# Ternary weight digits by a subtraction of bit patterns and a rounded tanh in an eight-core feed-forward kernel

## The chip, the cores and the metric

The kernel runs on all 8 cores of one Trainium2 chip. Every core computes its own 256 rows with the same program and the same weights, and no core sends anything to another. The metric is device time in microseconds (us) of the slowest core, as the median of several runs.

Engines carry the profile's short names: PE is TensorE, DVE is VectorE, ACT is ScalarE, POOL is GpSimd and SP is SyncE. Each works through its own instructions in the order of the program and waits at semaphores that the others raise.

## What is computed

Each core has 4 of the 32 batch items: 256 rows of 512 values. A row is first transformed by the 64x64 matrix of its item, plus a bias, then goes through a feed-forward layer whose weights are made ternary in groups of 64, and the result is added to the input.

```python
def _ternary_weight(w, group_size):          # group_size 64
    wb = w.astype(jnp.bfloat16)
    wg = wb.reshape(-1, group_size)
    scale = jnp.clip(jnp.mean(jnp.abs(wg), axis=-1, keepdims=True), 1e-08, None)
    q = jnp.clip(jnp.round(wg / scale), -1.0, 1.0)
    qs = (q * scale).reshape(w.shape).astype(w.dtype)
    return w + jax.lax.stop_gradient(qs - w)

y   = einsum('bct,bcd->bdt', x, cond_weights[item]) + bias   # 32 x 64 x 512
h   = square(relu(einsum('bsd,hd->bsh', y, ternary(W_fc))))   # hidden 2048
hn  = h * rsqrt(mean(h*h, axis=-1) + eps)
out = x + einsum('bsh,dh->bsd', hn, ternary(W_proj))
```

A digit q is 0 where |w| is at most half of the group's mean magnitude, and otherwise the sign of w.

## The kernel before

The weights come in as one long float32 array that DMAs on POOL's queue cast to bf16, into `w_raw`. It is cut into chunks, `CHUNKS`, numbered c = 0, 1, 2 and so on. W_fc has four quads of 2048 columns (4 tiles of 512 hidden units each). Quad 0 is cut into chunks 0, 1 and 2 (512, 512 and 1024 columns), quad 1 into chunks 3 and 4 (1024 each), quads 2 and 3 are whole (chunks 5 and 6, 2048 columns). W_proj's four quads are chunks 7 to 10, whole. There are 11 chunks.

A chunk goes through these steps:

- `absolute(c)`, DVE: the magnitude, bitwise and with 0x7FFF, into `w_abs` (2 buffers).
- `means(c)`, PE: four matmuls with `block_mean` give half of each group's mean in `mean_ps`. There is one such buffer, so `means(c)` waits until `half(c-1)` has read it.
- `half(c)`, DVE: reads `mean_ps` and writes `w_half` in bf16.
- `sign(c)`, ACT: sign of `w_raw` into `w_tern` (4 buffers). It waits for the chunk's DMA alone, and for `widened(c-4)`.
- `mask(c)`, DVE: `w_abs` > `w_half`. `ternary(c)`, DVE: sign times mask. `scale(c)`, DVE: times `w_half`, in bf16.
- `widen(c)`, ACT: a copy of the chunk as fp32r into `wt`, from where PE loads it. Chunk 10 is handled tile by tile: tiles 0 and 2 are widened on ACT (L342), tiles 1 and 3 are written as fp32r by DVE (L512).

PE then uses the chunk. `first_product(c)` multiplies y with a W_fc chunk into `z_ps`: 8 matmuls for each 128 hidden units (4 tiles, and y stands as `y_hi` + `y_lo`), 32 for a whole quad. When a quad q is complete, ACT runs `relu(q)`, `square(q)` (gives `h`) and `high(q)` (gives `h_hi`), DVE runs `low(q)` (gives `h_lo`), and PE runs `squares(q)` (the sum of h*h, `gram_ps`). `projection(c)` multiplies `h_hi` and `h_lo` of quad q with W_proj's chunk q into `acc_ps`, 16 matmuls. At the end DVE forms the norm and the sum with x (L529), row block by row block, and SP stores it.

The order on every engine is written out by hand. On DVE a step of the later stage reads `absolute(c+1)`, `mask(c)`, `ternary(c)`, `scale(c)`, `half(c+1)`, with a `low` in between. On ACT it reads `widen(c)`, `sign(c+2)`, with the relu, square and high of a quad in between. On PE it reads `means(c+2)`, then the product of chunk c (`means(5)`, `first_product(3)`; `means(10)`, `projection(8)`). `idle(n)` are matmuls on zeros that nothing uses: 14 at the start, 4 ahead of `first_product(0)`, 2 ahead of `means(4)`.

Of the kernel before, what the change touches and what calls it, by code (L numbers as in the profile page):

```python
# [5 lines left out]

# [24 lines left out]

CHUNKS = [
# [5 lines left out]
    ("fc", 2, 0, 4),  # L38
    ("fc", 3, 0, 4),
# [7 lines left out]
QUAD = 2048  # L47


def width(c):  # L50

    _, _, a, b = CHUNKS[c]
    return (b - a) * P
# [11 lines left out]
def build_adaln_ffn(nc, small, x, w_all, out):  # L65
# [10 lines left out]
    with ExitStack() as ctx:  # L76
# [9 lines left out]
        A_BUFS, M_BUFS, G_BUFS, W_BUFS = 2, 2, 4, 5  # L86
# [3 lines left out]
        w_mask = sb("w_mask", [P, M_BUFS, QUAD], BF16)  # L90
        w_tern = sb("w_tern", [P, G_BUFS, QUAD], BF16)
        w_half = sb("w_half", [P, NC, 512], BF16)
        wt = sb("wt", [P, W_BUFS, QUAD], F32R)
# [35 lines left out]
        ones8 = sb("ones8", [N_SUBJ, P], F32)  # L129

# [29 lines left out]
        sign_ready = sem("sign_ready")  # L160
        mask_ready = sem("mask_ready")
        tern_ready = sem("tern_ready")
        scaled = sem("scaled")
        widened = sem("widened")
        last_tern = sem("last_tern")
        last_final = sem("last_final")
# [12 lines left out]
        LAST = NC - 1  # L179

# [10 lines left out]
        def half_of(c):  # L191
            n = width(c)
            return w_half[:, c, 0:n].unsqueeze(1).to_broadcast([P, TILES, n])
# [50 lines left out]
        def _(act):  # L244
            def sign(c):
                act.wait_ge(w_in[c], 16)
                if c >= G_BUFS:
                    act.wait_ge(widened, c - G_BUFS + 1)
                nc.scalar.activation(part(w_tern, c), raw(c), ACT.Sign).then_inc(sign_ready, 1)  # L249

            def widen(c):
                act.wait_ge(scaled, c + 1)
                wait_wt_free(act, c)
                nc.scalar.copy(final_of(c), part(w_tern, c)).then_inc(widened, 1)  # L254
# [18 lines left out]
            act.wait_ge(dve_consts, 2)  # L273
            nc.scalar.copy(ones8_r[:, :], ones8[:, :]).then_inc(ones_ready, 1)
# [16 lines left out]
            sign(0)  # L291
            sign(1)
# [5 lines left out]
            widen(0)  # L298
            sign(2)

            widen(1)
            sign(3)

            widen(2)
            sign(4)

            widen(3)
            sign(5)

            widen(4)  # L310
            relu(0)
            square(0)
            sign(6)

            widen(5)
            sign(7)
            high(0)
            relu(1)

            widen(6)  # L320
            sign(8)
# [3 lines left out]
            widen(7)  # L325
            sign(9)
            relu(2)
            square(2)

            widen(8)  # L330
            sign(10)
            high(2)

            widen(9)
            relu(3)
            square(3)
            high(3)

            for j in (0, 2):
                act.wait_ge(scaled, LAST + 1 + j // 2)  # L340
                cols = slice(j * 512, (j + 1) * 512)
                nc.scalar.copy(final_of(LAST)[:, cols], part(w_tern, LAST)[:, cols]).then_inc(widened, 1)  # L342

        @block.vector
        def _(dve):
            def absolute(c):
                dve.wait_ge(w_in[c], 16)
                if c >= A_BUFS:
                    dve.wait_ge(mean_mm, c - A_BUFS + 1)
                    dve.wait_ge(mask_ready, c - A_BUFS + 1)  # L350
                nc.vector.tensor_scalar(part(w_abs, c).bitcast(I16), raw(c).bitcast(I16), 0x7FFF, None,  # L351
                                        ALU.bitwise_and).then_inc(abs_ready, 1)

            def half(c):
# [3 lines left out]
                                        ALU.max).then_inc(half_ready, 1)  # L358

            def mask(c):  # L360
                dve.wait_ge(half_ready, c + 1)
                dve.wait_ge(abs_ready, c + 1)
                if c >= M_BUFS:
                    dve.wait_ge(tern_ready, c - M_BUFS + 1)
                nc.vector.tensor_tensor(tiled(part(w_mask, c)), tiled(part(w_abs, c)), half_of(c),  # L365
                                        ALU.is_gt).then_inc(mask_ready, 1)

            def ternary(c):
                dve.wait_ge(mask_ready, c + 1)
                dve.wait_ge(sign_ready, c + 1)  # L370
                t = part(w_tern, c)
                nc.vector.tensor_tensor(t, t, part(w_mask, c), ALU.mult).then_inc(tern_ready, 1)  # L372
# [60 lines left out]
            half(0)  # L433
            absolute(1)
            mask(0)
            ternary(0)
            scale(0)
            half(1)
            y_low(0)
            y_low(1)  # L440
            mask(1)
            absolute(2)
            ternary(1)
            scale(1)
            half(2)

            mask(2)
            ternary(2)
            absolute(3)
            scale(2)  # L450
            half(3)

            absolute(4)
            mask(3)
            ternary(3)
            scale(3)
            half(4)

            absolute(5)
            mask(4)  # L460
            ternary(4)
            scale(4)
            half(5)

            absolute(6)
            mask(5)
            ternary(5)
            scale(5)
            half(6)

            absolute(7)
            mask(6)
            ternary(6)
            scale(6)
            half(7)

            absolute(8)
            mask(7)
            ternary(7)
            low(0)  # L480
            scale(7)
            half(8)

            absolute(9)
            mask(8)
            ternary(8)
            low(1)
            scale(8)
            half(9)

            absolute(10)
            mask(9)
            ternary(9)
            scale(9)
            half(10)
            low(2)

            mask(10)
            for j in range(4):
                cols = slice(j * 512, (j + 1) * 512)  # L500
                t = part(w_tern, LAST)[:, cols]
                if j == 0:
                    dve.wait_ge(mask_ready, LAST + 1)
                    dve.wait_ge(sign_ready, LAST + 1)
                if j == 3:
                    low(3)
                nc.vector.tensor_tensor(t, t, part(w_mask, LAST)[:, cols], ALU.mult).then_inc(last_tern, 1)
                dve.wait_ge(last_tern, j + 1)
                if j % 2 == 0:
                    nc.vector.tensor_tensor(t, t, w_half[:, LAST, :], ALU.mult).then_inc(scaled, 1)  # L510
                else:
                    nc.vector.tensor_tensor(final_of(LAST)[:, cols], t, w_half[:, LAST, :],  # L512
                                            ALU.mult).then_inc(last_final, 1)
# [19 lines left out]
        def _(pe):  # L533
# [10 lines left out]
            def first_product(c):  # L544

                _, q, a, b = CHUNKS[c]
                pe.wait_ge(widened, c + 1)
# [37 lines left out]
            def projection(c):  # L585
                pe.wait_ge(widened, c + 1)
# [51 lines left out]
            squares(0)  # L638

            means(7)  # L640
            first_product(5)

            means(8)
            first_product(6)
            squares(1)

            means(9)
            projection(7)

            means(10)  # L650
# [81 lines left out]
```

## Time and profile before

| | |
|---|---|
| median of 3 runs | 67.65 us (66.96 to 67.72) |
| profiled execution, its own time | 67.91 us |
| its span, first to last instruction, slowest core (core 7) | 66.1 us |
| spans of the other cores | 64.8 to 65.4 us |
| granted TensorE clock, core 7 / the others | 0.971 / 0.987 to 1.000 |
| busy, share of core 7's span | PE 86%, DVE 83%, ACT 70%, POOL 11% |
| PE, DVE and ACT instructions | 340, 90, 48 |

The page and all rows are of core 7 of the profiled execution. A row gives start and duration in us from the start of the span. Matmuls are pipelined, so that one starts before the one ahead of it has ended. "Idle before" is the time in which the engine did nothing ahead of an instruction, with what ended it.

### The profile page before, as it was taken

The page shows a single profiled execution, that of the slowest core. Times are in us where ns is not written, and L with a number is a line of the kernel's source. Part 1 is how long each engine was busy: PE and PEld are TensorE (multiplying, and loading weights), DVE is VectorE, ACT ScalarE, POOL GpSimd, SP SyncE. Part 2 cuts the span into 40 slices and gives each one's busy share as a digit, 9 for nine tenths or more (in the row PEclk, how much of TensorE's full clock was granted, in tenths as well). Part 3 has the DMA queues.
Part 4 walks back from the last instruction along what each step waited for, and adds up shares of the span by engine and source line. Part 5 has one row for each costly group of instructions (what it writes and reads, how often), then busy time and mean ns, then how long its engine had stood idle before and what let it go on. Part 6 is the DMA issues. An engine that isn't in the chain of part 4 may idle for free.

```text
span 66.1 us, 941 instructions; the slowest of 8 cores (64.8 to 66.1 us)
## 1 busy us (share of the span) xinstructions
PE 56.7 (86%) x340; PEld 44.2 (67%) x340; DVE 54.7 (83%) x90; ACT 46.4 (70%) x48; POOL 7.4 (11%) x19
## 2 busy tenths in 40 slices
PE   2996669999379798999998899999999999999800
PEld 1341576497249394995993899878488988998400
DVE  4579376896999999999999999999999999952350
ACT  5456256919094999999999999999999998300000
POOL 3999700000000000000000000000000000004000
PEclk9999998559999999999999999999999999999998
DMA  0899999999999999999300000000000000000034
GB/s 0 236 177 136 146 160 150 176 166 159 173 154 136 156 186 173 166 173 166 60 0 0 0 10 0 0 0 0 0 0 0 5 0 0 0 10 0 0 139 178
DMA packets 2309, 5.61 MB, mean 85 GB/s; under 512 B 256, under 2 KB 512, under 8 KB 2304
## 3 DMA queue, kind: packets, MB, share of 16 engines
q0 software_dynamic: 1584, 4.20, 42.0%
q1 hardware_dynamic: 720, 1.35, 7.3%
q8 instruction: 3, 0.05, 0.3%
q14 instruction: 2, 0.02, 0.1%
HBM read 9.21 MB, written 0.52 MB: 147 GB/s over the span
## 4 chain that ended last, share of the span: by engine, by line
PE 49%; ACT 13%; DMA 11%; DVE 11%; issue 10%; DVEq 1%; ACTq 0%; POOLq 0%
PE acc_ps L578 22%; DMA w_raw<-w_all 11%; PE z_ps L555 8%; PE gram_ps L566 8%; ACT w_tern L249 6%; PE mean_ps L540 6%; ACT wt L254 4%; DVE w_mask L365 3%; PE acc_ps L593 3%; DVE w_tern L372 2%; PE z_ps L605 2%; ACT z_relu L260 2%; ACT h_hi L270 1%; DVE w_abs L351 1%; PE z_ps L600 1%
## 5 line engine op out<-in xcount | busy, mean ns | idle before, releaser
L555 PE MATMUL z_ps<-y_hi,wt 128*128 128x256 f32 x64 | 17.3, 307 | 0.5 <-ACT wt L254 0.5
L254 ACT CAST wt<-w_tern 128x2048 fp32r<-128x2048 bf16 (+2 forms) x10 | 13.9, 1386 | 4.4 <-DVE w_tern L377 4.3
L249 ACT ACTIVATE w_tern<-w_raw 128x2048 bf16<-128x2048 bf16 (+2 forms) x11 | 15.9, 1442 | 1.2 <-DMA w_raw<-w_all 1.2
L555 PE MATMUL z_ps<-y_lo,wt 128*128 128x256 f32 x64 | 16.0, 288 | 0.0
L555 PEld LDWEIGHTS z_ps<-y_hi,wt 128*128 128x128 f32 x64 | 12.7, 199 | 2.0 <-ACT wt L254 1.5
L578 PE MATMUL acc_ps<-wt,h_hi 128*128 128x512 f32 x32 | 13.0, 405 | 0.0
L555 PEld LDWEIGHTS z_ps<-y_lo,wt 128*128 128x128 f32 x64 | 12.6, 198 | 0.1
L578 PE MATMUL acc_ps<-wt,h_lo 128*128 128x512 f32 x32 | 12.5, 390 | 0.0
L540 PE MATMUL mean_ps<-w_abs,block_mean 128*128 128x512 bf16 (+2 forms) x44 | 9.0, 331 | 3.4 <-DVE w_abs L351 3.3
L365 DVE TENSOR_TENSOR w_mask<-w_abs,w_half 128x2048 bf16<-128x2048 bf16 (+2 forms) x11 | 10.2, 929 | 0.0
L372 DVE TENSOR_TENSOR w_tern<-w_tern,w_mask 128x2048 bf16<-128x2048 bf16 (+2 forms) x10 | 9.0, 905 | 0.3
L377 DVE TENSOR_TENSOR w_tern<-w_tern,w_half 128x2048 bf16<-128x2048 bf16 (+2 forms) x10 | 9.0, 904 | 0.2
L540 PEld LDWEIGHTS mean_ps<-w_abs,block_mean 128*128 128x128 bf16 x44 | 3.5, 100 | 7.2 <-DVE w_abs L351 4.1
L593 PE MATMUL acc_ps<-warm 128*128 128x512 bf16 x20 | 7.2, 522 | 1.2 <-DVE warm L385 1.2
L566 PE MATMUL gram_ps<-h 128*128 128x128 f32 x64 | 7.8, 275 | 0.0
L566 PEld LDWEIGHTS gram_ps<-h 128*128 128x128 f32 x64 | 7.6, 192 | 0.2
L357 DVE TENSOR_SCALAR w_half<-mean_ps 128x512 bf16<-128x512 f32 (+2 forms) x11 | 6.0, 541 | 1.8 <-PE mean_ps L540 1.6
L578 PEld LDWEIGHTS acc_ps<-wt,h_hi 128*128 128x128 f32 x32 | 6.0, 188 | 1.6 <-ACT wt L254 0.3
L351 DVE TENSOR_SCALAR w_abs<-w_raw 128x2048 int16<-128x2048 int16 (+2 forms) x11 | 6.0, 542 | 1.3 <-DMA w_raw<-w_all 1.2
L578 PEld LDWEIGHTS acc_ps<-wt,h_lo 128*128 128x128 f32 x32 | 6.0, 188 | 1.2
L241 POOL TENSOR_TENSOR rinv<-ms_eps,minus_half 128x2 f32<-128x2 f32 x1 | 0.7, 717 | 52.4 <-DVE ms_eps L522 52.4
L230 POOL DMA_DIRECT2D w_raw<-w_all x11 | 6.1, 559 | 0.8 <-POOLq L709 0.8
(48 smaller groups left out, 47.2 us busy)
## 6 DMA issues: line engine op xcount, KB each, us to landing
w_raw<-w_all POOLq DMA_DIRECT2D x6, 512.0 KB, 19.8
w_raw<-w_all POOLq DMA_DIRECT2D x3, 256.0 KB, 9.4
x_sb<-x SPq DMA_DIRECT2D x2, 256.0 KB, 5.0
out<-x_sb SPq DMA_DIRECT2D x2, 256.0 KB, 2.1
small_sb<-small SPq DMA_DIRECT2D x1, 291.0 KB, 3.0
w_raw<-w_all POOLq DMA_DIRECT2D x2, 128.0 KB, 7.2
```

The lines of the kernel that those rows point to most:

```text
L230: pool.dma_start(raw(c), w_all[P * first_column(c):P * (first_column(c) + columns(c))] .rearrange("(p n) -> p n", p=P)).then_inc(w_in[c], 16)
L249: nc.scalar.activation(part(w_tern, c), raw(c), ACT.Sign).then_inc(sign_ready, 1)
L254: nc.scalar.copy(final_of(c), part(w_tern, c)).then_inc(widened, 1)
L351: nc.vector.tensor_scalar(part(w_abs, c).bitcast(I16), raw(c).bitcast(I16), 0x7FFF, None, ALU.bitwise_and).then_inc(abs_ready, 1)
L365: nc.vector.tensor_tensor(tiled(part(w_mask, c)), tiled(part(w_abs, c)), half_of(c), ALU.is_gt).then_inc(mask_ready, 1)
L372: nc.vector.tensor_tensor(t, t, part(w_mask, c), ALU.mult).then_inc(tern_ready, 1)
L377: nc.vector.tensor_tensor(t, t, half_of(c), ALU.mult).then_inc(scaled, 1)
L540: mm = nc.tensor.matmul(mean_ps[:, 0:n], block_mean[:, :], tiled(part(w_abs, c))[:, t, :], start=(t == 0), stop=(t == TILES - 1))
L555: mm = nc.tensor.matmul(z_ps[:, q % 2, j * ROWS:(j + 1) * ROWS], fc_stationary(q, j, t), y[:, t, :], start=(t == 0 and y is y_hi), stop=(t ...
L566: mm = nc.tensor.matmul(gram_ps[:, m, :], of_rows, of_rows, start=(q == 0 and j == 0 and m == 0), stop=(q == NQ - 1 and j == 3 and m == MT ...
L578: mm = nc.tensor.matmul(acc_ps[:, m, :], h_part[:, q, j, rows], tiled(final_of(c))[:, j, :], start=(q == 0 and j == 0 and h_part is h_hi), ...
L593: nc.tensor.matmul(warm_ps, warm[:, 0:P], warm[:, :], start=True, stop=True)
```

## The change

The digits are formed in another way. `half(c)` gets a second instruction on DVE: the bit pattern of `w_half`, read as int16, minus the constant `LEVEL`, into `w_off` (2 buffers). `difference(c)`, DVE, subtracts `w_off` from the bit pattern of `w_raw`, as int16, into `w_diff` (2 buffers). `digit(c)`, ACT, reads `w_diff` as bf16, takes a tanh of it with a large scale, and writes it as int16, rounded: -1, 0 or 1, into `w_tern`. `sign`, `mask` and `ternary` are gone. A tanh on 128 ones at the start of ACT's program has the table loaded.

`scale(c)` multiplies the digits (int16) with `w_half` (bf16). For the chunks in `DIRECT` (0, 1, 4, 6, 8) it writes fp32r into `wt` itself, and ACT does not widen them. For W_proj's chunks it does three tiles in bf16, which ACT widens (1536 columns), and DVE writes the fourth as fp32r.

Quads 2 and 3 of W_fc are two chunks each, so there are 13 chunks: 0 to 8 of W_fc (chunks 2 to 8 have 1024 columns) and 9 to 12 of W_proj. `wait_final(c)` waits for the counters that say that chunk c lies in `wt`.

The orders on DVE, ACT and PE are written anew. The diff, cut to its core:

```diff
-    ("fc", 2, 0, 4),
-    ("fc", 3, 0, 4),
+    ("fc", 2, 0, 2),
+    ("fc", 2, 2, 4),
+    ("fc", 3, 0, 2),
+    ("fc", 3, 2, 4),
...
+DIRECT = (0, 1, 4, 6, 8)
+FC_CHUNKS = 9
...
-            def sign(c):
-                act.wait_ge(w_in[c], 16)
+            def digit(c):
+                act.wait_ge(diff_ready, c + 1)
                 if c >= G_BUFS:
-                    act.wait_ge(widened, c - G_BUFS + 1)
-                nc.scalar.activation(part(w_tern, c), raw(c), ACT.Sign).then_inc(sign_ready, 1)
+                    wait_final(act, c - G_BUFS)
+                nc.scalar.activation(part(w_tern, c).bitcast(I16), part(w_diff, c).bitcast(BF16), ACT.Tanh,
+                                     scale=DIGIT_SCALE).then_inc(digit_ready, 1)
...
+                nc.vector.tensor_scalar(w_off[:, c % D_BUFS, 0:n], w_half[:, c, 0:n].bitcast(I16), LEVEL, None,
+                                        ALU.subtract).then_inc(off_ready, 1)
...
+            def difference(c):
+                dve.wait_ge(off_ready, c + 1)
+                if c >= D_BUFS:
+                    dve.wait_ge(digit_ready, c - D_BUFS + 1)
+                n = width(c)
+                nc.vector.tensor_tensor(tiled(part(w_diff, c)), tiled(raw(c)).bitcast(I16),
+                                        w_off[:, c % D_BUFS, 0:n].unsqueeze(1).to_broadcast([P, TILES, n]),
+                                        ALU.subtract).then_inc(diff_ready, 1)
             def scale(c):
-                dve.wait_ge(tern_ready, c + 1)
-                t = tiled(part(w_tern, c))
-                nc.vector.tensor_tensor(t, t, half_of(c), ALU.mult).then_inc(scaled, 1)
+                dve.wait_ge(digit_ready, c + 1)
+                digits = tiled(part(w_tern, c).bitcast(I16))
+                if c in DIRECT:
+                    nc.vector.tensor_tensor(tiled(final_of(c)), digits, half_of(c), ALU.mult
+                                            ).then_inc(direct_ready, 1)
+                    return
+                n = tiles_to_widen(c)
+                nc.vector.tensor_tensor(tiled(part(w_tern, c))[:, 0:n, :], digits[:, 0:n, :], half_of(c, n),
+                                        ALU.mult).then_inc(scaled, 1)
+                if n < TILES:
+                    wait_wt_free(dve, c)
+                    nc.vector.tensor_tensor(tiled(final_of(c))[:, n, :], digits[:, n, :], w_half[:, c, :],
+                                            ALU.mult).then_inc(direct_ready, 1)
...
             means(1)
-            idle(4)
+            means(2)
+            idle(3)
             first_product(0)
-            means(2)
             first_product(1)
             means(3)
-            idle(2)
...
+            means(12)
+            projection(10)
+
+            projection(11)
             squares(3)
...
+            projection(12)
```

On DVE the stretch that prepares the second W_proj chunk reads, before (chunk 8's `absolute` to chunk 9's `half` of the old numbering, where `absolute` is L351, `mask` L365, `ternary` L372, `low` L382, `scale` L377 and `half` L357):

```order
L351 TENSOR_SCALAR w_abs<-w_raw 128x2048
L365 TENSOR_TENSOR w_mask<-w_abs,w_half 128x2048
L372 TENSOR_TENSOR w_tern<-w_tern,w_mask 128x2048
L382 TENSOR_TENSOR h_lo<-h,h_hi 128x1024
L377 TENSOR_TENSOR w_tern<-w_tern,w_half 128x2048
L357 TENSOR_SCALAR w_half<-mean_ps 128x512
```

And now (`half` is L389 and L394, `scale` L414 and L418, `low` L424, `difference` L402, `absolute` L383):

```order
L389 TENSOR_SCALAR w_half<-mean_ps 128x512
L394 TENSOR_SCALAR w_off<-w_half 128x512
L414 TENSOR_TENSOR w_tern<-w_tern,w_half 128x1536
L418 TENSOR_TENSOR wt<-w_tern,w_half 128x512
L424 TENSOR_TENSOR h_lo<-h,h_hi 128x1024
L402 TENSOR_TENSOR w_diff<-w_raw,w_off 128x2048
L383 TENSOR_SCALAR w_abs<-w_raw 128x2048
L389 TENSOR_SCALAR w_half<-mean_ps 128x512
```

`absolute` has moved from the head of the step to its end: in place of four instructions, none now stands between it and the `half` of the same chunk.

On ACT the stretch of quads 2 and 3 reads, before (`widen` L254, `sign` L249, `relu` L260, `square` L267, `high` L270):

```order
L254 CAST wt<-w_tern 128x2048
L249 ACTIVATE w_tern<-w_raw 128x2048
L260 ACTIVATE z_relu<-z_ps 128x1024
L267 ACTIVATE h<-z_relu 128x1024
L254 CAST wt<-w_tern 128x2048
L249 ACTIVATE w_tern<-w_raw 128x2048
L270 ACTIVATE h_hi<-z_relu 128x1024
```

And now (`digit` L281, `relu` L294, `widen` L288, `square` L301, `high` L304):

```order
L281 ACTIVATE w_tern<-w_diff 128x2048
L294 ACTIVATE z_relu<-z_ps 128x1024
L281 ACTIVATE w_tern<-w_diff 128x2048
L288 CAST wt<-w_tern 128x1536
L301 ACTIVATE h<-z_relu 128x1024
L304 ACTIVATE h_hi<-z_relu 128x1024
```

The `widen` of a chunk, which stood ahead of a later chunk's `sign`, now stands behind the next chunk's `digit`.

On PE the start reads, before (`means(1)`, `idle(4)`, `first_product(0)`):

```order
L605 MATMUL z_ps<-bias_lo,ones_r 128x512
L540 MATMUL mean_ps<-w_abs,block_mean 128x128 x4
L593 MATMUL acc_ps<-warm 128x512 x4
L555 MATMUL z_ps<-y_hi,wt 128x256
L555 MATMUL z_ps<-y_lo,wt 128x256
```

And now (`means(1)`, `means(2)`, `idle(3)`, `first_product(0)`):

```order
L635 MATMUL z_ps<-bias_lo,ones_r 128x512
L570 MATMUL mean_ps<-w_abs,block_mean 128x128 x4
L570 MATMUL mean_ps<-w_abs,block_mean 128x256 x4
L623 MATMUL acc_ps<-warm 128x512 x3
L585 MATMUL z_ps<-y_hi,wt 128x256
```

`means(2)` has moved ahead of the idle matmuls and of the first product.

## Rows read from the trace of the kernel before

**Rows 1.** The page's busy line: busy us, share of the span, instructions
```profile
PE 56.7 (86%) x340; PEld 44.2 (67%) x340; DVE 54.7 (83%) x90; ACT 46.4 (70%) x48; POOL 7.4 (11%) x19
```

**Rows 2.** The chain that ended last, in order of time: start us, us, what
```profile
36.67 4.09 PE z_ps L555 x32
...
43.41 3.68 PE acc_ps L578 x16
...
53.48 3.64 PE acc_ps L578 x16
57.12 1.78 PE gram_ps L566 x16
58.91 3.20 PE acc_ps L578 x14
```

**Rows 3.** DVE in order of time: start us, duration us, line, operation, tile, shape
```profile
24.68 0.68 DVE L351 TENSOR_SCALAR w_abs<-w_raw 128x2048 int16<-128x2048 int16 x1
25.28 1.22 DVE L365 TENSOR_TENSOR w_mask<-w_abs,w_half 128x2048 bf16<-128x2048 bf16 x1
...
28.94 0.68 DVE L357 TENSOR_SCALAR w_half<-mean_ps 128x512 bf16<-128x512 f32 x1
29.54 0.68 DVE L351 TENSOR_SCALAR w_abs<-w_raw 128x2048 int16<-128x2048 int16 x1
```

**Rows 4.** PE in order of time: the mean matmuls of a 1024 and a 2048 chunk
```profile
17.72 0.61 PE L540 MATMUL mean_ps<-w_abs,block_mean 128*128 128x256 bf16 x4 [1.04 <-DVE w_abs L351]
...
25.42 1.04 PE L540 MATMUL mean_ps<-w_abs,block_mean 128*128 128x512 bf16 x4 [0.32 <-DVE w_abs L351]
```

**Rows 5.** Groups of instructions by shape: count, then busy us, mean ns of one
```profile
L249 ACT ACTIVATE w_tern<-w_raw 128x2048 bf16<-128x2048 bf16 x6 | 11.4, 1906 | 0.0
L254 ACT CAST wt<-w_tern 128x2048 fp32r<-128x2048 bf16 x5 | 9.5, 1893 | 0.0
...
L382 DVE TENSOR_TENSOR h_lo<-h,h_hi 128x1024 fp32r<-128x1024 f32 x4 | 4.9, 1219 | 0.0
...
L249 ACT ACTIVATE w_tern<-w_raw 128x1024 bf16<-128x1024 bf16 x3 | 3.2, 1057 | 0.0
L254 ACT CAST wt<-w_tern 128x1024 fp32r<-128x1024 bf16 x3 | 3.1, 1048 | 3.0 <-DVE w_tern L377 2.8
...
L377 DVE TENSOR_TENSOR w_tern<-w_tern,w_half 128x1024 bf16<-128x1024 bf16 x3 | 2.1, 690 | 0.1
...
L512 DVE TENSOR_TENSOR wt<-w_tern,w_half 128x512 fp32r<-128x512 bf16 x2 | 1.4, 692 | 0.1
...
L357 DVE TENSOR_SCALAR w_half<-mean_ps 128x256 bf16<-128x256 f32 x3 | 1.3, 422 | 0.8 <-PE mean_ps L540 0.7
...
L351 DVE TENSOR_SCALAR w_abs<-w_raw 128x1024 int16<-128x1024 int16 x3 | 1.3, 420 | 0.0
...
L351 DVE TENSOR_SCALAR w_abs<-w_raw 128x512 int16<-128x512 int16 x2 | 0.6, 295 | 1.3 <-DMA w_raw<-w_all 1.2
```

**Rows 6.** DVE in order of time at the start: `half(1)` and the two `y_low`
```profile
11.81 0.29 DVE L357 TENSOR_SCALAR w_half<-mean_ps 128x128 bf16<-128x128 f32 x1 [0.71 <-PE mean_ps L540]
12.02 1.28 DVE L425 TENSOR_TENSOR y_lo<-z_ps,y_hi 128x512 fp32r<-128x512 f32 x2
```

**Rows 7.** The same groups by shape: one operation on 32-bit and on 16-bit operands
```profile
L414 DVE TENSOR_TENSOR cond_mul<-small_sb,onehot 128x512 f32<-128x512 f32 x2 | 1.4, 687 | 0.0
...
L365 DVE TENSOR_TENSOR w_mask<-w_abs,w_half 128x512 bf16<-128x512 bf16 x2 | 0.8, 416 | 0.0
```

**Rows 8.** PE in order of time, the waits ahead of the clock's fall
```profile
6.57 1.13 PE L600 MATMUL z_ps<-cond_w,x_sb 128*128 128x128 f32 x8 [0.66 <-ACT cond_w L289]
8.78 0.38 PE L540 MATMUL mean_ps<-w_abs,block_mean 128*128 128x128 bf16 x4 [1.07 <-DVE w_abs L351]
```

**Rows 9.** A stretch, core 7: busy us of PE, PEld, DVE, ACT, POOL, granted clock, DMA
```profile
11.00:15.00 4.00, 4.00 (x19) 2.87 (x19) 3.02 (x8) 2.56 (x5) 0.00 (x0) 0.57 1.13 175
```

**Rows 10.** The weight tile `w_raw`: DMAs from issue to landing
```profile
DMA to landing us min/median/max: 7.1/12.6/25.9
```

More of the change, by code:

```diff
@@ L7 @@
+import math
 from contextlib import ExitStack
@@ L273, in _ @@
             act.wait_ge(dve_consts, 2)
+            nc.scalar.activation(table_sb[:, :], ones8[:, :], ACT.Tanh).then_inc(table_loaded, 1)
             nc.scalar.copy(ones8_r[:, :], ones8[:, :]).then_inc(ones_ready, 1)
@@ L290, in _ @@
                                    cond_sel[rows, m, :]).then_inc(cond_ready, 1)
-            sign(0)
-            sign(1)
+            digit(0)
             for bank in range(2):
@@ L433, in _ @@
             half(0)
+            difference(0)
             absolute(1)
-            mask(0)
-            ternary(0)
+            half(1)
+            difference(1)
             scale(0)
-            half(1)
             y_low(0)
             y_low(1)
-            mask(1)
             absolute(2)
-            ternary(1)
             scale(1)
             half(2)
-            mask(2)
-            ternary(2)
+            difference(2)
             absolute(3)
+            half(3)
             scale(2)
-            half(3)
+            difference(3)
@@ L453, in _ @@
             absolute(4)
-            mask(3)
-            ternary(3)
+            half(4)
             scale(3)
-            half(4)
+            difference(4)
             absolute(5)
-            mask(4)
-            ternary(4)
+            half(5)
             scale(4)
-            half(5)
+            difference(5)
             absolute(6)
-            mask(5)
-            ternary(5)
+            half(6)
             scale(5)
-            half(6)
+            difference(6)
             absolute(7)
-            mask(6)
@@ L473, in _ @@
-            ternary(6)
+            half(7)
             scale(6)
-            half(7)
+            difference(7)
             absolute(8)
-            mask(7)
-            ternary(7)
-            low(0)
[L481 to L486, printed above, removed]
-            low(1)
[L488 to L495, printed above, removed]
-            low(2)
@@ L498, in _ @@
[L498 to L513, printed above, removed]
+            half(8)
@@ new lines, in _ @@
+            scale(7)
+            difference(8)
+            absolute(9)
+            half(9)
+            scale(8)
+            low(0)
+            difference(9)
+            absolute(10)
+            half(10)
+            scale(9)
+            low(1)
+            difference(10)
+            absolute(11)
+            half(11)
+            scale(10)
+            difference(11)
+            absolute(12)
+            low(2)
+            half(12)
+            scale(11)
+            difference(12)
@@ L515, in _ @@
+            scale(12)
+            low(3)
             dve.wait_ge(gram_mm, 1)
```

115 lines of the change are left out of this document (56 added, 59 removed).

## The prediction

> **What bounds the kernel now.** I read the busy shares first. PE, DVE and ACT are busy for 56.7, 54.7 and 46.4 us of a 66.1 us span [rows 1], so no single engine explains the time by its sum, and the waits have to be read. The chain of waits, in order of time, has two parts. From 36.67 us on it lies on PE without a gap: a first product 4.09, then W_proj's products at 3.64 to 3.68 each, with squares (1.78) and means between them [rows 2]. Before that it passes between DVE and ACT. DVE in order of time shows why. A full chunk costs 29.54 - 24.68 = 4.86 us there, and DVE hardly waits. Between `absolute(c+1)` and `half(c+1)` stand mask, ternary and scale, 28.94 - 25.28 = 3.66 us [rows 3]. The mean matmuls on PE take 0.61 us for 1024 columns and 1.04 for 2048 [rows 4] and run under that work. So the order of DVE's program hides the trip to PE and back. Weights are no limit: no DMA took over 25.9 us from its issue to its landing [rows 10], so the last of them, issued early too, has landed long before its `absolute`, and the change makes that later, not earlier.
>
> **The change, what it saves.** Per 2048 columns DVE loses mask, ternary and scale (3.66 us) and gets `w_off`, `difference` and `scale`. ACT's `digit` has the shape of `sign`, 1.06 us for 1024 columns and 1.91 for 2048, and its `widen` (1.05 and 1.89) goes away for five chunks and falls to 1536 columns for four [rows 5], which I put between the two, at 1.47. By busy time alone this looks like a gain. Prices without a row of their own: `difference` lies between a 16-bit operation of its size (0.69 for 1024 columns, so 1.22 for 2048) [rows 3, 5] and the 32-bit rate, 687 ns against 416 for 512 columns [rows 7]. I take the 16-bit rate, since the int16 `absolute` already runs far above the 32-bit one [rows 5]. `w_off` has at most 512 columns and lies between nothing and 0.30, the `absolute` of 512. I take 0.22. A scale that writes fp32r costs 0.69 for 512 [rows 5] and 1.22 for 1024, like `low`. The tanh's table is loaded once, where the copy's is now, since the order of ACT shows one load in front of all of them: nothing.
>
> The Trainium skill, "VectorE: DVE Perf Modes", section "What auto-detection actually checks", gives the doubled rate to a two-source operation when every tensor is 16-bit with step 1. It does not ask for bf16, and by it `difference` costs 1.22 for 2048 columns. The rows here show it for bf16 alone. With the 32-bit rate it would be 2.3 us, and the sum below 5.5 higher.
>
> **What it costs: the order.** DVE's new step reads `half(c+1)`, `scale(c)`, `difference(c+1)`, `absolute(c+2)`, and then at once `half(c+2)`. Nothing covers the means any more. A step is then a sum. An instruction behind an independent one starts 0.09 before that one ends (24.68 + 0.68 against 25.28), behind its own input 0.03 after it (25.28 + 1.22 against 26.54 for the next), and to another engine go 0.05. For 2048 columns with a `low`: `half` 0.71, `w_off` 0.20, scale of three tiles 0.87, fourth tile 0.60, `low` 1.13, `difference` 1.13, `absolute` 0.69, means 1.04, two crossings 0.10: 6.5 us, where it is 4.86 + 1.13 = 6.0 now. So DVE, relieved of work, steps no faster. For 1024 columns it is 2.9, or 3.4 where DVE writes fp32r, 6.3 for a quad against 4.86.
>
> Worse, the three engines now wait in a ring. `widen(c)` stands behind `digit(c+1)` on ACT. That needs `difference(c+1)`, which needs `half(c+1)` and so `means(c+1)`. On PE a mean stands behind a product, and the product waits for a `widen`. Before, `sign` waited for a DMA only. I follow core 7 around:
>
> - Start: `half(1)` at 11.81, and two `y_low` take 1.20 [rows 6]. With `w_off`, `difference` (0.33) and the fp32r `scale(0)` (0.60) in front of them, `absolute(2)` starts at 14.5. PE has nothing in between. Then 0.42 + 0.05, `means(2)` 0.45, three idle matmuls 0.65, the first products 0 and 1 (half of 4.09, 2.0), `means(3)` 0.61, 0.05: `half(3)` at 18.7.
> - 0.45 + 0.13 + `scale(2)` 0.60 + `difference(3)` 0.73, `digit(3)` 0.96, `widen(2)` 1.05, 0.05: product 2 at 22.7. Product 2.0, `means(5)` 0.61, 0.05: `half(5)` at 25.3.
> - One step of 3.4: `half(6)` at 28.8. Then 0.45 + 0.13 + 0.60 + 0.73, `digit(6)`, `widen(5)` and crossing 2.06: product 5 at 32.8. Product 2.0, `squares(0)` 1.78, `means(8)` 0.66: `half(8)` at 37.2.
> - Steps of 3.6 (chunk 9 has 2048 columns) and 6.1 (direct scale and `low(0)`): `half(10)` at 46.9. Then 0.71 + 0.20 + 0.87 + 0.60 + 1.13 + 1.26 = 4.8, `digit(10)` 1.81, `widen(9)` 1.47, 0.05: `projection(9)` at 55.0.
> - 3.68 + 1.78 + `means(12)` 1.09: `half(12)` at 61.6. 0.71 + 0.20 + 0.87 + 0.60 + 1.26 = 3.6, 1.81 + 1.47 + 0.05: `projection(11)` at 68.5.
> - The last two projections and the end are as now, 66.1 - 53.48 = 12.6 [rows 2]: span 81.1.
>
> The same sum for the old order gives its last projection 59.2, and the trace has 58.91 [rows 2]. The profiled time is 67.91 for that span, so 1.8 lies around it: 82.9. It was 0.26 above the median.
>
> **The clock.** PE would wait for over 3 us ahead of `means(2)`, `means(11)` and `projection(11)`, and 1 to 2 us ahead of `means(4)`, product 2, product 5 and `projection(9)`. On core 7 waits of 0.66 and 1.07 us [rows 8] were followed by a fall to 1.2 GHz: over 11 to 15 us the granted clock was 0.57 [rows 9], (1 - 0.57) x 4 = 1.7 us of full-speed work lost. The other cores lost none, and core 7's span is 0.9 longer than their middle. A fall costs between that 0.9 and 1.7, on PE's part of the ring. I take about four falls at 1.1: 4.4. Together 82.9 + 4.4 - 0.3 = 87.0.
>
> The Trainium skill, "TensorE: Matmul & The Clock Gate", section "HAM oscillation — how this bites in real kernels", tells of a kernel whose every wait let the clock fall, so that each burst began cold. By that rule seven waits would cost seven times, the third rival here. The trace bears it out for one core only.
>
> **The rivals.**
>
> - The clock stays up as it does on seven cores now: 82.6, with 81 to 84 for the crossings. The waits are longer and more than now, which speaks against it. Chance 0.15.
> - The int16 subtraction runs at the 32-bit rate: `difference` 1.07 more for a full chunk and 0.53 for a 1024 one, on the ring in nearly every step, 5.5 in all: 92. Chance 0.07.
> - The clock falls at each of the seven waits, or stays down between them, 7 x 1.7 = 12 at most, not all on the ring: 92 to 95. Chance 0.15.
> - The other side: the means are back when `half` asks for them, and the saving counts. Then PE runs through from its first product at 15 us: the 25.4 us that it runs through now (36.67 to 58.91 + 3.20) [rows 2], three more quads of first products at 4.09, one squares at 1.78 and six quads' means at 1.04 [rows 4], 45.7 in all, and 4.0 to the end of the span: 64.7, with 1.8 around it and 0.3 less for the median 66.2. It needs 1.1 us of other work between `absolute` and `half` of each chunk, and the written order has none except one `low`. From about 0.3 us of exposed wait a chunk on it is no gain. That the engines would take instructions out of order has no row for it. Chance 0.02, and 0.01 for within 2%.
>
> **How the numbers follow.** The forecast, the ring with several falls of the clock, has 0.60. It gives 87.0, and 84 to 90 for its own spread. The range takes in the first rival's better half and the edge of the dear ones: 82 to 92. About 2% is what a measurement of this kernel can tell from no change. Faster 0.02, same 0.01, slower 0.97.
>
> **What would show it.** Right: DVE idle ahead of L389 for about 0.8 us with 1024 columns and 1.2 with 2048, released by the mean matmuls; waits of 2 to 3 us there for `half(8)` and `half(12)`; PE idle over 3 us ahead of the first `means` of 256 columns and of `projection(11)`; `digit` rows as long as `sign`'s; `difference` at 0.69 and 1.22; granted clock well under 0.95 on all cores. Wrong: DVE still busy for over 80% of its span, or the chain on PE alone from 35 us on. A clock near 1.0 would take 4 us off; a `difference` of 2.3 us would add 5.

## The result and the profile after

| | before | changed | reordered (below) |
|---|---|---|---|
| median | 67.41 us (66.96 to 67.72) | 92.23 us (91.91 to 92.76) | 65.55 us (65.37 to 66.0) |
| profiled span, slowest core | 66.1 | 90.1 | 64.2 |
| granted clock, lowest and highest core | 0.971 to 1.000 | 0.859 to 0.933 | 0.995 to 1.000 |
| PE / DVE / ACT busy | 86 / 83 / 70% | 73 / 56 / 47% | 86 / 78 / 66% |

The change makes the kernel slower by a factor of 1.365 (95% interval 1.349 to 1.380). The forecast was 87.0 us: 5.2 too low, and the median lies 0.2 above the end of the range. Some executions fall in a slower state (two of these four; the other two took 91.91 and 91.97 us): factors and their intervals come from the fast ones alone, medians from all.

The page of the kernel after, slowest core: span and busy lines (they answer to [rows 1]), the granted clock in tenths for 40 slices, and four groups.

```profile
span 90.1 us, 969 instructions; the slowest of 8 cores (84.5 to 90.1 us)
...
PE 65.9 (73%) x345; PEld 51.2 (57%) x345; DVE 50.8 (56%) x98; ACT 42.2 (47%) x47; POOL 8.4 (9%) x21
...
PEclk9999995558855699999999999955599997599997
...
L281 ACT ACTIVATE w_tern<-w_diff 128x1024 int16<-128x1024 bf16 (+2 forms) x13 | 16.3, 1253 | 31.1 <-DVE w_diff L402 31.1
...
L389 DVE TENSOR_SCALAR w_half<-mean_ps 128x256 bf16<-128x256 f32 (+2 forms) x13 | 6.3, 487 | 22.8 <-PE mean_ps L570 22.8
L608 PE MATMUL acc_ps<-wt,h_hi 128*128 128x512 f32 x32 | 15.4, 483 | 5.0 <-ACT wt L288 5.0
...
L570 PE MATMUL mean_ps<-w_abs,block_mean 128*128 128x256 bf16 (+2 forms) x52 | 10.3, 326 | 11.4 <-DVE w_abs L383 11.4
```

DVE and ACT have less work (50.8 for 54.7 us, 42.2 for 46.4), as intended, and all three engines stand and wait for each other: ACT 31.1 us for a difference, DVE 22.8 for the means, PE 11.4 for a magnitude and 5.0 for a weight chunk. PE's own 65.9 us are hardly more work: 345 instructions for 340, many of them at the low clock. The clock row shows four dips.

The chain that ended last, in order of time (start us, us, what). Where [rows 2] lay on PE without a gap from 36.67 on, the chain now goes round all three engines up to 75.8. One turn of the late ring, then the end:

```profile
58.18 1.47 ACT wt L288
...
59.69 6.45 PE acc_ps L608 x16
66.14 1.78 PE gram_ps L596 x16
67.92 0.88 PE mean_ps L570 x4
68.82 0.70 DVE w_half L389
...
71.31 1.15 DVE w_diff L402
...
74.30 1.46 ACT wt L288
...
75.80 5.31 PE acc_ps L608 x16
81.11 1.78 PE gram_ps L596 x16
82.89 3.20 PE acc_ps L608 x14
```

The order and the places are those of the prediction. What is not: `projection(9)` takes 6.45 and `projection(11)` 5.31 us, for 3.68 and 3.64 in [rows 2]. The prices, by shape (count, busy us, mean ns of one, idle before), beside [rows 5]:

```profile
L281 ACT ACTIVATE w_tern<-w_diff 128x2048 int16<-128x2048 bf16 x4 | 7.6, 1910 | 11.6 <-DVE w_diff L402 11.6
...
L402 DVE TENSOR_TENSOR w_diff<-w_raw,w_off 128x2048 int16<-128x2048 int16 x4 | 4.9, 1218 | 0.0
...
L414 DVE TENSOR_TENSOR w_tern<-w_tern,w_half 128x1536 bf16<-128x1536 int16 x4 | 3.8, 953 | 2.0 <-ACT w_tern L281 2.0
L410 DVE TENSOR_TENSOR wt<-w_tern,w_half 128x1024 fp32r<-128x1024 int16 x3 | 3.7, 1218 | 0.0
...
L394 DVE TENSOR_SCALAR w_off<-w_half 128x256 int16<-128x256 int16 x7 | 1.6, 227 | 0.3
```

The int16 subtraction runs at 1.218 us for 2048 columns, the price taken, not the 32-bit one. The rule of the Trainium skill, "VectorE: DVE Perf Modes", section "What auto-detection actually checks", which was weighed in the prediction, agrees with this trace.

### The profile page after: what moved, and what is told of

It reads as the page before. It is cut to its first block, busy times and chain, and to the rows that moved or that the text cites. A ratio compares the mean times of both kernels' runs of the same rounds, so it can differ in the third digit from the quotient of the medians.

```text
span 90.1 us, 969 instructions; the slowest of 8 cores (84.5 to 90.1 us)
## 1 busy us (share of the span) xinstructions
PE 65.9 (73%) x345; PEld 51.2 (57%) x345; DVE 50.8 (56%) x98; ACT 42.2 (47%) x47; POOL 8.4 (9%) x21
## 4 chain that ended last, share of the span: by engine, by line
PE 45%; DVE 24%; issue 13%; ACT 9%; DMA 5%; DVEq 1%; ACTq 0%
PE acc_ps L608 17%; PE z_ps L585 10%; PE mean_ps L570 7%; DVE w_diff L402 6%; PE gram_ps L596 6%; ACT wt L288 5%; DMA small_sb<-small 5%; DVE w_half L389 4%; DVE h_lo L424 3%; ACT w_tern L281 2%; PE z_ps L630 2%; DVE w_abs L383 2%; DVE w_tern L414 2%; DVE wt L418 1%; PE acc_ps L623 1%
## 5 line engine op out<-in xcount | busy, mean ns | idle before, releaser
L281 ACT ACTIVATE w_tern<-w_diff 128x1024 int16<-128x1024 bf16 (+2 forms) x13 | 16.3, 1253 | 31.1 <-DVE w_diff L402 31.1
L585 PE MATMUL z_ps<-y_hi,wt 128*128 128x256 f32 x64 | 20.2, 342 | 2.5 <-ACT wt L288 2.5
L389 DVE TENSOR_SCALAR w_half<-mean_ps 128x256 bf16<-128x256 f32 (+2 forms) x13 | 6.3, 487 | 22.8 <-PE mean_ps L570 22.8
L585 PE MATMUL z_ps<-y_lo,wt 128*128 128x256 f32 x64 | 18.8, 321 | 0.0
L570 PE MATMUL mean_ps<-w_abs,block_mean 128*128 128x256 bf16 (+2 forms) x52 | 10.3, 326 | 11.4 <-DVE w_abs L383 11.4
L402 DVE TENSOR_TENSOR w_diff<-w_raw,w_off 128x1024 int16<-128x1024 int16 (+2 forms) x13 | 10.5, 809 | 0.1
L288 ACT CAST wt<-w_tern 128x1024 fp32r<-128x1024 bf16 (+1 forms) x8 | 9.9, 1243 | 0.0
L414 DVE TENSOR_TENSOR w_tern<-w_tern,w_half 128x1024 bf16<-128x1024 int16 (+1 forms) x8 | 6.6, 819 | 2.0 <-ACT w_tern L281 2.0
L383 DVE TENSOR_SCALAR w_abs<-w_raw 128x1024 int16<-128x1024 int16 (+2 forms) x13 | 6.3, 481 | 0.0
L424 DVE TENSOR_TENSOR h_lo<-h,h_hi 128x1024 fp32r<-128x1024 f32 x4 | 4.9, 1220 | 0.8 <-ACT h_hi L304 0.8
```

The source lines that it names most:

```text
L281: nc.scalar.activation(part(w_tern, c).bitcast(I16), part(w_diff, c).bitcast(BF16), ACT.Tanh, scale=DIGIT_SCALE).then_inc(digit_ready, 1)
L288: nc.scalar.copy(final_of(c)[:, 0:n], part(w_tern, c)[:, 0:n]).then_inc(widened, 1)
L389: nc.vector.tensor_scalar(w_half[:, c, 0:n], mean_ps[:, 0:n], HALF_FLOOR, None, ALU.max).then_inc(half_ready, 1)
L402: nc.vector.tensor_tensor(tiled(part(w_diff, c)), tiled(raw(c)).bitcast(I16), w_off[:, c % D_BUFS, 0:n].unsqueeze(1).to_broadcast([P, TILE ...
L414: nc.vector.tensor_tensor(tiled(part(w_tern, c))[:, 0:n, :], digits[:, 0:n, :], half_of(c, n), ALU.mult).then_inc(scaled, 1)
L424: nc.vector.tensor_tensor(h_lo[:, q, :, :], h[:, q, :, :], h_hi[:, q, :, :].bitcast(F32), ALU.subtract).then_inc(h_lo_ready, 1)
```

## Experiments

**1. The clock held up.** Matmuls on zeros fill PE's waits; the other engines' programs stay as they are.

```diff
             means(1)
+            idle(13)
             means(2)
...
+            idle(6)
             means(4)
+            idle(4)
             first_product(2)
...
+            idle(14)
             means(11)
+            idle(6)
             projection(9)
...
+            hold(14)
             projection(11)
```

`hold(14)` is 14 such matmuls that first wait for the last `half`, so that they may write `mean_ps`.

> The changed kernel, with matmuls on zeros in PE's long waits (13 ahead of means(2), 6 ahead of means(4), 4 ahead of product 2, 14 ahead of means(11), 6 ahead of projection(9), 14 ahead of projection(11)); the result is as before. Theory (order 15 us, fallen clock 9 us): the granted clock stays near 1.0, the ring of waits stays as it is, the span falls from 90.1 to about 81 and the time to 82.6 (81.5 to 84). Rival one, the clock has no part in it and PE's products are slow for another reason: 92, whatever the clock shows. Rival two, the waits come from the slow products, so that a full clock takes most of them away: under 76.

Measured: 83.73 us (83.53 to 84.52), a factor of 1.238 (1.225 to 1.250) on before. Spans by core, all eight:

```profile
core 0: 81.5 us, clock 1.000
core 1: 81.2 us, clock 1.000
core 2: 82.2 us, clock 0.979
core 3: 81.5 us, clock 1.000
core 4: 81.1 us, clock 0.993
core 5: 80.5 us, clock 0.998
core 6: 81.1 us, clock 0.992
core 7: 82.7 us, clock 0.979
```

The middle is 81.1 to 81.5, and the ring was laid out to 81.1. Cores 2 and 7 are 0.7 to 1.6 us above that. They had one fall left, near the start: over 12 to 16 us core 7's granted clock was 0.64. So the clock was held up on six of the eight cores in this execution. The milestones of the prediction, beside core 4 of this run and core 7 of the changed kernel (start in us):

| | predicted | clock held up | changed | changed less predicted |
|---|---|---|---|---|
| `half(3)` | 18.7 | 18.12 | 21.20 | 2.5 |
| product 2 | 22.7 | 22.08 | 25.17 | 2.5 |
| `half(5)` | 25.3 | 24.75 | 29.86 | 4.6 |
| `half(6)` | 28.8 | 28.26 | 33.36 | 4.6 |
| `half(8)` | 37.2 | 36.68 | 41.78 | 4.6 |
| `projection(9)` | 55.0 | 54.58 | 59.69 | 4.7 |
| `half(12)` | 61.6 | 61.19 | 68.82 | 7.2 |
| `projection(11)` | 68.5 | 68.17 | 75.80 | 7.3 |
| last projection | 73.9 | 73.88 | 82.89 | 9.0 |

The ring of waits is right to within 0.7 us at every step. The last column grows in four jumps, 2.5, 2.1, 2.5 and 1.7, and stands still between them. On core 7 each fall began inside a wait of PE, at 13.9, 24.2, 58.3 and 75.4 us, in the waits ahead of `means(2)`, product 2, `projection(9)` and `projection(11)`. PE in order of time in the changed kernel shows the second jump:

```profile
23.48 0.61 PE L570 MATMUL mean_ps<-w_abs,block_mean 128*128 128x256 bf16 x4 [2.32 <-DVE w_abs L383]
25.17 0.58 PE L585 MATMUL z_ps<-y_hi,wt 128*128 128x256 f32 x1 [1.07 <-ACT wt L288]
```

and its windows (busy us of PE, PEld, DVE, ACT, POOL, then granted clock, DMA share and GB/s) how long the clock stays at 0.50, which is 1.2 GHz:

```profile
22.00:24.00 2.00, 0.52 (x4) 0.31 (x4) 1.43 (x3) 0.88 (x1) 0.00 (x0) 1.00 1.02 166
24.00:26.00 2.00, 0.93 (x5) 0.83 (x5) 1.83 (x5) 1.11 (x2) 0.00 (x0) 0.54 1.02 184
26.00:28.00 2.00, 2.00 (x11) 2.00 (x11) 0.36 (x2) 1.95 (x2) 0.00 (x0) 0.50 1.06 172
28.00:30.00 2.00, 2.00 (x11) 1.72 (x11) 0.14 (x1) 0.04 (x1) 0.00 (x0) 0.50 1.09 178
30.00:32.00 2.00, 2.00 (x15) 2.00 (x14) 1.93 (x4) 0.00 (x0) 0.00 (x0) 0.75 0.51 96
```

That is (0.46 + 0.50 + 0.50 + 0.25) x 2 = 3.4 us of full-speed work refused, twice the 1.7 of [rows 9]. A product of 16 matmuls takes 3.78 us in it instead of 2.17 (product 5, at full clock), and `half(5)` waits for that product.

**2 to 4. A price for each fall.** The zeros ahead of `means(2)` alone; those up to product 2; those from `means(11)` on. Each is the edit above, cut to that part.

> The changed kernel with 13 matmuls on zeros ahead of means(2) and no others added: of the four falls of the changed kernel's clock only the one over 14 to 21 us has its cause taken away, so this run prices a single fall. Theory one (every low stretch is paid for where PE's work is a part of the ring, some 2 us of the 2.5 by which half(3) came late): half(3) near 18.7 in place of 21.2, the other falls as they are, span 87 to 88, time 89 to 90. The prediction's price of 1.1 a fall: half(3) about 20, span 89, time 91. Rival (falls depend on each other: PE that was busy before a wait is not slowed after it): the fall at product 2 goes as well, span 85 to 86, time 87 to 88.

> The zeros of the changed kernel's undisturbed-clock version, but only those up to product 2 (13 ahead of means(2), 6 ahead of means(4), 4 ahead of product 2). It takes away falls one and two. Theory one (2.2 each, and falls add up): half(6) at 28.8 in place of 33.4, granted clock near 1.0 up to 56 us, span 85.5 to 86.5, time 87.3 to 88.3. At 1.1 each: time 90.

> The complement of the run before: zeros only from means(11) on (14 ahead of means(11), 6 ahead of projection(9), 14 ahead of projection(11)). Falls three and four go. Theory one: half(6) near 33.4 as in the changed kernel, last projection 14.9 after projection(9) in place of 23.2 less their waits; span 85.5 to 86.5, time 87.3 to 88.3; what this run and the one before save together equals the 8.5 that all zeros save, within 1. If a slow start had been hidden by later waits (falls don't add up), the two together would save clearly more or less than that.

| zeros | median | saved of 92.23 |
|---|---|---|
| ahead of `means(2)` | 90.21 (89.79 to 90.41) | 2.0 |
| up to product 2 | 87.67 (87.5 to 88.02) | 4.6 |
| from `means(11)` on | 87.67 (87.29 to 89.68) | 4.6 |
| all | 83.73 | 8.5 |

The page's clock row of the three, in that order:

```profile
PEclk9999999996558999999999998555999975569999
```
```profile
PEclk9999999999999999999999996557999965579999
```
```profile
PEclk9999995558955599999999999999999999999997
```

Each takes away the falls that it covers and no other. The first fall costs 2.0 us, the second 2.5, the last two, which were not parted, 4.6 together. They add up: 4.6 + 4.6 = 9.2 is 0.7 over the 8.5. Against 91.94, the middle of the changed kernel's two quickest executions, each saving is 0.3 smaller. The first run came out 0.2 above the 89 to 90 expected for it, the two others as expected. The rival in which a busy PE before one wait saves the next falls: in the first of the three the dip at product 2 is still there.

**5. The old instructions in the new kind of order.** In the kernel before, each `absolute(c+1)`, from chunk 3 on, moves right ahead of `half(c+1)`.

```diff
-            absolute(6)
             mask(5)
             ternary(5)
             scale(5)
+            absolute(6)
             half(6)
```

> The kernel before, with one edit on DVE: from chunk 3 on, absolute(c) stands right ahead of half(c), behind mask, ternary and scale of the chunk ahead, and no longer ahead of them. Digits, chunks, ACT and PE as before. Theory (the order alone makes the loss: the means' trip is exposed, and a mean now waits behind products that wait for DVE): the same sum over the three engines' orders gives a span of 77.1 at full clock, so 78.7, and with one to three falls of the clock at 2.2 each 81 to 85. Rival one, only the trip is exposed, 8 times about 1.1 us: 76. Rival two, the new operations and the split chunks make the loss, not the order: 67 to 69.

Measured: 80.85 us (80.49 to 81.52), a factor of 1.191 (1.179 to 1.203). DVE in order of time now has the gap that the prediction priced at 1.2 us for a 2048 chunk:

```profile
24.61 0.68 DVE L351 TENSOR_SCALAR w_abs<-w_raw 128x2048 int16<-128x2048 int16 x1
26.43 0.69 DVE L357 TENSOR_SCALAR w_half<-mean_ps 128x512 bf16<-128x512 f32 x1 [1.13 <-PE mean_ps L541]
...
33.49 0.69 DVE L357 TENSOR_SCALAR w_half<-mean_ps 128x512 bf16<-128x512 f32 x1 [1.98 <-PE mean_ps L541]
...
39.90 0.69 DVE L357 TENSOR_SCALAR w_half<-mean_ps 128x512 bf16<-128x512 f32 x1 [1.33 <-PE mean_ps L541]
```

So more than half of the loss comes without one new instruction, from the place of `absolute` alone. Nearly all of that is the order and not the clock. In one execution core 4 kept a clock of 1.000 and had a span of 77.1 us, the very sum worked out for a full clock, about 12 above the kernel before. The seven other cores of that execution, at 0.925 to 0.956, had 77.4 to 78.6. In the profiled execution each core shows two or three dips, at a middle span of 78.4: here they cost 1.3 us in all, and not 2.2 each. So the time came out just under the 81 to 85 expected. The last two rows show why on core 1. Its clock was at 0.50 from 30.6 to 37.5 us, but `mask`, `ternary` and `scale` kept DVE at work beside the slow product, and its waits only grew from 1.13 to 1.98 and 1.33.

**6. Undoing that part.** The changed kernel with `scale(c-1)` between `absolute(c+1)` and `half(c+1)`, and the same with zeros in PE's waits.

```diff
             half(6)
-            scale(5)
             difference(6)
             absolute(7)
+            scale(5)
             half(7)
```

> The changed kernel, with one edit on DVE: a step reads half(c), difference(c), absolute(c+1), scale(c-1), so that difference is early and a scale stands between absolute(c+1) and half(c+1). ACT and PE as changed. Theory: the trip to PE is covered in most steps and digit starts earlier, the sum gives a span of 74.7 at full clock, so 76.2, and 78 to 82 with two or three falls of the clock. PE still makes half(8) and half(12) wait behind products, for over 1.5 us. Rival, the new operations cost the time and not their order: 90 to 92.

> The kernel in which scale(c-1) stands between absolute(c+1) and half(c+1) and difference comes before it (the edit tried ahead of this one), with matmuls on zeros in PE's waits, so that the clock has no part. Theory: covering the means' trip and asking for digits earlier takes 81.1 - 74.7 = 6.5 us off the span, so 74.7 to 76 and a time of 76 to 77.5; what was measured without the zeros (84.56) held about 6 to 8 us of fallen clock. Rival, the zeros delay the means and nothing is won: 82 or more.

The one move does two things: it fills the gap ahead of `half`, and it lets `difference`, and so `digit`, start earlier. These were not parted.

Without zeros: 84.56 us (83.01 to 85.38), which is 1.0 to 3.4 above the 78 to 82 expected. With them: 78.43 us (78.04 to 78.8), 0.9 above what was expected, at spans of 74.5 to 76.3 where 74.7 was worked out. The difference, 5 to 6 us, is the clock again, which I had thought less of. DVE's rows of the run without zeros (the first four) and with them (the last) show what the cover doesn't reach:

```profile
22.78 0.69 DVE L402 TENSOR_TENSOR w_tern<-w_tern,w_half 128x1024 bf16<-128x1024 int16 x1
23.57 0.42 DVE L377 TENSOR_SCALAR w_half<-mean_ps 128x256 bf16<-128x256 f32 x1
...
25.23 0.68 DVE L402 TENSOR_TENSOR w_tern<-w_tern,w_half 128x1024 bf16<-128x1024 int16 x1
29.30 0.42 DVE L377 TENSOR_SCALAR w_half<-mean_ps 128x256 bf16<-128x256 f32 x1 [3.39 <-PE mean_ps L546]
```
```profile
24.30 0.42 DVE L377 TENSOR_SCALAR w_half<-mean_ps 128x256 bf16<-128x256 f32 x1 [1.36 <-PE mean_ps L546]
```

`half(4)` no longer waits. `half(5)` still does, because `means(5)` stands behind product 2 on PE, and that behind `widen(2)` on ACT: 1.36 us at full clock, and 3.39 where the clock was at 0.50 from 24 to 30 us.

**7. ACT's order alone,** with zeros in PE's waits (their numbers fitted to this order): `widen` 2, 10 and 11 stand ahead of the next chunk's `digit`, the relu, square and high of a quad lie elsewhere, and the other engines are as in the changed kernel. The end of the list:

```diff
             digit(9)
-            relu(2)
             digit(10)
             widen(9)
-            square(2)
-            high(2)
-            digit(11)
-            widen(10)
             relu(3)
+            widen(10)
             square(3)
-            digit(12)
-            widen(11)
             high(3)
+            digit(11)
+            widen(11)
+            digit(12)
             widen(12)
```

> The changed kernel with one edit on ACT's order: widen(c) stands ahead of digit(c+1) or digit(c+2) from chunk 9 on and ahead of digit(c+1) for chunk 2, relu and square of a quad come earlier, squares' high follows at once; DVE and PE keep the changed order (matmuls on zeros in PE's waits hold the clock). Theory: the ring DVE, ACT, PE is a cost of its own beside the exposed trip, the sum gives 77.1 in place of 81.1, so 78.6 (77.5 to 80). DVE still waits 0.7 to 1.2 us ahead of every half. Rival, the trip to PE is all there is: 82 to 83.5, as with the clock alone held up.

Measured: 79.87 us (79.2 to 82.43), spans 76.5 to 77.4, as expected. So with the clock held up ACT's order is worth 83.73 - 79.87 = 3.9 us and DVE's 83.73 - 78.43 = 5.3. Neither opens the ring alone.

**8. The chunks whole again.** Quads 2 and 3 of W_fc in one chunk each, so 11 chunks, `DIRECT` (0, 1, 4).

```diff
-    ("fc", 2, 0, 2),
-    ("fc", 2, 2, 4),
-    ("fc", 3, 0, 2),
-    ("fc", 3, 2, 4),
+    ("fc", 2, 0, 4),
+    ("fc", 3, 0, 4),
```

> The changed kernel with quads 2 and 3 of W_fc as whole chunks again (11 chunks; DIRECT is 0, 1 and 4), its orders those of the changed kernel with the two halves' steps joined; no zeros in the waits. Theory (order, not chunk size): the same sum gives a span of 78.1 at full clock against 81.1, since two trips fewer are exposed, and with three to four falls of the clock 84 to 89 in all. Rival, splitting the quads is what pays and costs nothing: over 92. Rival, the split makes most of the loss: under 80.

Measured: 88.45 us (87.72 to 88.8), spans 79.7 to 86.9, clock 0.875 to 0.956. The split costs 3.8 us. By the same sum as in the prediction two trips round the ring fewer are worth 3.0 at full clock. How the 3.8 divide among trips, the clock and the other set of direct chunks was not told apart.

**9. All three orders opened.** The instructions of the changed kernel, none added or left out, in another order on DVE, ACT and PE (ACT's is that of experiment 7). Between `absolute(c)` and `half(c)` there now stand several instructions of other chunks, and `means` stand ahead of the products. A piece of each list:

```diff
 # DVE
             half(8)
-            scale(7)
+            difference(7)
+            scale(6)
             difference(8)
-            absolute(9)
+            absolute(10)
+            scale(7)
             half(9)
+            absolute(11)
+            difference(9)
             scale(8)
-            low(0)
-            difference(9)
-            absolute(10)
             half(10)
 # PE
+            idle(3)
             means(2)
-            idle(3)
+            means(3)
             first_product(0)
+            means(4)
             first_product(1)
-            means(3)
-            means(4)
-            first_product(2)
             means(5)
+            first_product(2)
```

> The changed kernel with its very instructions in another order on DVE, ACT and PE, so that each mean is asked for one or two chunks ahead, squares stand behind the next chunk's means, and widen(c) stands ahead of digit(c+1) where its scale allows. Theory (nothing but order and clock stands against this way of making digits): PE has no wait of over 1 us from its first product on, the clock stays up, and the sum gives a span of 63.7 and a time of 65.2 (64.5 to 67), below the kernel before. Rival, the new operations or the smaller chunks cost in themselves: over 68.

> The reordered version of the changed kernel once more, beside the next one on the same chip, in five rounds: 65.2 to 66.5, ratio 0.97 to 0.98 to the kernel before.

Measured: 66.34 us (65.74 to 68.3), a factor of 0.976 (0.965 to 0.987), and again with more runs 65.55 us, 0.978 (0.974 to 0.983). The same instructions that took 92.2 us take 65.6. The chain of the first of these runs:

```profile
23.39 3.82 PE z_ps L561 x32
27.21 0.45 PE mean_ps L546 x4
27.66 1.79 PE gram_ps L572 x16
29.45 0.86 PE mean_ps L546 x4
30.31 3.83 PE z_ps L561 x32
...
47.01 0.88 PE mean_ps L546 x4
47.89 1.78 PE gram_ps L572 x16
49.68 10.80 PE acc_ps L584 x46
```

From 23 us on PE sets the time without a gap, at full clock, and DVE, at 78% busy, has slack. The spans of the second run, 63.0 to 64.2, lie near the 64.7 that the prediction's last rival gives for a PE that runs through.

**10. The old instructions, reordered too.** Is that 2% from the cheaper digits or from the order?

```diff
             half(8)
             absolute(9)
             mask(8)
+            ternary(7)
+            scale(7)
+            half(9)
             ternary(8)
-            low(1)
+            low(0)
+            mask(9)
             scale(8)
-            half(9)
```

> The kernel before, its very instructions (sign, mask, ternary, scale, 11 chunks), in another order on DVE, ACT and PE by the same aim: absolute two chunks ahead, a mean behind every product, relu, square and high early. Theory one (PE's sum of about 45 us is the bound of both, and the way of making digits decides nothing once the order hides it): a span of 63.8 at full clock and 65.3 to 66.8, the same as the reordered new one within 1%. Theory two (the new way's 3 to 4 us less of DVE and ACT work are needed to keep PE fed): 1 us or more above the reordered new one, near 67.5.

Measured: 67.36 us in the median of 12 runs, with a factor of 0.997 (0.991 to 1.002), which is no difference from before. The spans tell more: 63.4 to 63.9 in the profiled execution, which took 66.38 us, as short as the other's 63.0 to 64.2 with its 66.0. The time around the slowest core's span was 2.5 us here and 1.8 there, and in other executions of this kernel single cores ran to 65 or 66 us, most of them at a granted clock of 0.94 to 0.97, where the reordered new kernel, run beside it, stayed above 0.98. PE is the bound in both, and in the profiled execution the order alone shortens the span by over 1 us. The times went with the second theory (near 67.5), the spans with the first (63.8). Whether the remaining 1.8% (0.978 for 0.997) belongs to the digits was not settled.

## Why the prediction came out as it did

- **What bounds the kernel, and the cover.** Right. The old order hid the trip to PE and back. Exposing it costs the old instructions 13 us, 12 of them at full clock (experiment 5).
- **The prices.** Right: `difference` 1.218 and 0.685, `digit` 1.910 and 1.055, fp32r scale 1.218 and 0.684, `w_off` 0.23 at 256 columns and 0.29 at 512 for 0.22 taken. `widen` of 1536 columns was 1.457 for 1.47. One table load, as said.
- **The ring, span 81.1 at full clock.** Right to 0.7 us, shown by experiment 1, milestone by milestone. These are 15 of the 24 us by which the span grew.
- **The clock, "I take about four falls at 1.1: 4.4".** This step failed, in its size: the price of a fall. The count came out, on core 7 and on six others, but no row had given it, so that is in part luck: core 3 had two. The seven waits share the four falls: one at `means(2)`, one between `means(4)` and product 2, one between `means(11)` and `projection(9)`, one at `projection(11)`, none at product 5. The price was 2.2 in the mean: 9.0 us of span on core 7, 2.5, 2.1, 2.5 and 1.7, and 2.0 to 2.5 by experiments 2 to 4. The price had been taken from the span that core 7 lost to its one fall before (0.9 over the other cores) and the work refused then (1.7). Both rows came from a kernel in which other work lay beside PE's. That this is why they were too small is an argument, which experiment 5 bears out (1.3 us for two or three falls). Here a whole product or projection, with the means behind it, falls into each low stretch, three of the four refused 3.4 us, and DVE and ACT wait for just that. Of the (1 - 0.861) x 90.1 = 12.5 us that core 7 was refused, 9.0 reached the end, 72%. With 2.2 in place of 1.1 the forecast would have been 91.4. The rest is the small last term, taken as -0.3: the profiled execution (91.91) was 0.3 below the median, not above it.
- **The rivals.** The time is that of "the clock falls at each of the seven waits" (92 to 95), but the mechanism is not: it fell four times, each dearer. The rule of the Trainium skill, "TensorE: Matmul & The Clock Gate", section "HAM oscillation — how this bites in real kernels", as a rule for every wait, isn't what this trace shows: the waits of 1.09 us ahead of product 5 and of 0.67 and 0.78 ahead of `means(9)` and `means(10)` passed at 1.00, and core 3 kept its clock through the waits of 2.32 and 1.07 us up to product 2 and of 3.37 at `projection(11)`, at a span of 84.5 where the others had 88.6 to 90.1. The 32-bit rate for the subtraction, which would also have given 92, is out by its row. Nothing ran through on PE.
- **What would show it.** DVE's waits ahead of L389 were 0.70 and 1.13 for the plain steps (0.8 and 1.2 said) in the changed kernel too. For `half(8)` 2.73, and for `half(12)` 5.39 where 2 to 3 was said, 2.5 of it the low clock. PE's waits ahead of `means(2)` and `projection(11)` were 3.21 and 3.37.

## What to carry to other kernels

Write down, for each engine, what stands between the instruction that sends work away and the one that waits for it. If nothing stands there, the trip is paid once per chunk, and if every engine does that, splitting chunks can cost instead of helping (here 3.8 us). When such a ring contains PE, price each fall of the clock by the whole burst of matmuls that follows the wait, not by what a fall cost in a kernel that covered it. Before dropping a change that saves work but loses time, try its instructions in an order of their own: here 92.2 us became 65.6.

## What the runs showed of the hardware

- The falls here are separate. Keeping PE busy ahead of one wait removes that fall and leaves the next: 92.23, 90.21, 87.67.
- 13 or 14 matmuls on zeros in a wait of 3 us took its fall away and cost the ring nothing that could be seen (five of eight spans at 81.1 to 81.5 for 81.1 worked out).
- A fall can begin while PE is busy: on core 7 of experiment 1 at about 11.4 us, with PE at work from 9.2 on, after waits of 0.73, 0.56 and 0.31.
- The same refused work costs more or less by what waits for it: 9.0 of 12.5 us on core 7 of the changed kernel, about 1.3 of 5 to 7 in experiment 5.
- The same waits need not give the same fall. On core 7 the clock fell at 24.2 us, after a wait of 2.32 and a mean of 0.61, at the start of the wait of 1.07. Core 3 had the same three and kept its clock.
- DVE subtracts int16 patterns, and multiplies int16 by bf16 into bf16, at one rate: 0.685 and 0.684 us for 1024 columns. Mixed 16-bit types cost nothing here.
